# Audio tower on one core: another order in the first group, scores one iteration ahead there, and the last group's router work behind gate and up

**Profiler page.** One profiled execution on the slowest core, in us unless ns is written; L12 is line 12 of the kernel. 1 busy time (PEld: TensorE's weight loads), 2 busy tenths in 40 slices (PEclk: granted clock), 3 DMA queues, 4 the chain that ended last, 5 costly groups with the idle time before them and its releaser, 6 DMA issues.

```text
span 2168.4 us, 60171 instructions
## 1 busy us (share of the span) xinstructions
PE 2133.9 (98%) x18714; PEld 2035.9 (94%) x18714; DVE 1807.3 (83%) x5498; ACT 1347.9 (62%) x5245; POOL 778.3 (36%) x1178
## 2 busy tenths in 40 slices
PE   6999999999999999999999999999999999999998
PEld 6899999999999999999999999999999999999998
DVE  6788888888888888888888888888888888888876
ACT  5666755566755567655667555666556676556672
POOL 3233333243433343332434333433333333324323
PEclk8999999999999999999999999999999999999999
DMA  7100111100111101111001111011110011110000
GB/s 197 32 24 21 37 37 37 32 17 25 37 37 37 32 6 36 37 37 32 21 21 37 37 37 32 16 26 37 37 34 25 17 34 37 37 32 22 14 26 11
DMA packets 61086, 72.39 MB, mean 33 GB/s; under 512 B 14661, under 2 KB 47161, under 8 KB 61041
## 3 DMA queue, kind: packets, MB, share of 16 engines
q1 hardware_dynamic: 51537, 63.10, 10.8%
q0 software_dynamic: 8928, 8.42, 1.7%
q10 hardware_dynamic: 576, 0.30, 0.1%
HBM read 28.89 MB, written 8.55 MB: 17 GB/s over the span
## 4 chain that ended last, share of the span: by engine, by line
PE 95%; DVE 1%; ACT 1%; issue 1%; DMA 1%; POOL 0%; ACTq 0%; POOLq 0%; DVEq 0%
PE ps L515 28%; PE ps L533 15%; PE ps L443 14%; PE ps L446 8%; PE ps L466 7%; PE ps L474 7%; PE ps L491 7%; PE ps L550 5%; PE ps L551 2%; PE ps L406 2%; PE ps L388 1%; ACT p L672 1%; PE ps L398 0%; DMA h<-in_x_dram,idx 0%; DMA score<-in_L_tok_b_dram 0%
## 5 line engine op out<-in xcount | busy, mean ns | idle before, releaser
L1274 POOL TENSOR_TENSOR h_lo<-th,h_hi 128x348 fp32r<-128x348 f32 x384 | 356.0, 945 | 460.0 <-ACT h_hi L691 459.0
L515 PE MATMUL ps<-yT,w_hi 128*128 128x348 f32 x1536 | 495.7, 323 | 0.0
L672 ACT ACTIVATE p<-ps,nmx 87x87 f32<-87x87 f32 x1536 | 489.4, 337 | 7.5 <-DVE nmx L918 6.1
L515 PE MATMUL ps<-yT,w_rest 128*128 128x348 f32 x1536 | 369.8, 322 | 0.0
L533 PE MATMUL ps<-w_down,h_hi 128*116 128x384 f32 x1152 | 329.4, 351 | 0.0
L672 ACT ACTIVATION_READ_ACCUMULATOR p<-ps,nmx 87x1 f32 x1536 | 322.3, 210 | 0.0
L515 PEld LDWEIGHTS ps<-yT,w_hi 128*128 128x128 f32 x1536 | 291.8, 190 | 0.0
L515 PE MATMUL ps<-yT,w_lo 128*128 128x348 f32 x768 | 277.2, 361 | 8.8 <-DVE th L940 7.5
L1213 POOL DMA_INDIRECT h<-in_x_dram,idx x93 | 122.7, 1319 | 416.2 <-issue 390.1
L515 PEld LDWEIGHTS ps<-yT,w_rest 128*128 128x128 f32 x1536 | 269.8, 189 | 0.0
L660 ACT ACTIVATE qk<-ps 128x348 f32<-128x348 f32 x288 | 132.6, 460 | 183.7 <-PE ps L443 183.6
(11 more groups left out here) (145 smaller groups left out, 4904.0 us busy)
## 6 DMA issues: line engine op xcount, KB each, us to landing
v<-vt SPq DMA_DIRECT2D x64, 240.0 KB
xt<-in_x_dram SPq DMA_DIRECT2D x32, 336.0 KB
v<-vt SPq DMA_DIRECT2D x64, 144.0 KB
out_dram<-acc SPq DMA_DIRECT2D x31, 252.0 KB
v<-vt SPq DMA_DIRECT2D x64, 48.0 KB
v<-vt SPq DMA_DIRECT2D x64, 39.0 KB
v<-vt SPq DMA_DIRECT2D x64, 30.0 KB
h<-in_x_dram,idx POOLq DMA_INDIRECT x93, 4.0
```

The lines of the kernel that those rows point to most:

```text
L515: last = mm(dst, w[:, c0:c0 + 128], yT[:, xk, :], start=(k == 0), stop=(k == 4))
L672: af(p[:, u % 2, b, :], ps[0:KEEP, u % 2, b * KEEP:(b + 1) * KEEP], ACT.Exp, scale=-1.0, bias=nmx[:, u // 2 % 2, u % 2, b:b + 1], accum_ou ...
L1274: q.tensor_tensor(h_lo[:, c, :], th[:, c % 4, :], h_hi[:, c, :].bitcast(F32), ALU.subtract).then_inc(S["h_los"], 1)
```

**Timings so far.**

| | us |
|---|---|
| median of 3 runs | 2169.42 (2165.77 to 2170.08) |
| the profiled execution | 2170.2, span 2168.4 |
| PE, PEld busy | 2133.9 (98%), 2035.9 (94%) |
| DVE, ACT, POOL busy | 1807.3 (83%), 1347.9 (62%), 778.3 (36%) |
| granted clock of TensorE, mean | 0.994 of full speed |

**Computes.**

```python
def reference(x, ...):                       # x: 128 x 125 x 192, float32
    h = _L0_tok_ref(x, gamma, beta, w, b)    # layernorm, score = xn.w + b, keep the 87 best of 125 tokens, in order of score
    h = h + _L0_attn_ref(_layernorm(h), w_qkv, w_out, b_out)   # 12 heads of 64, softmax(q k / 8) v, projected to 192
    h = h + _L0_ffn_ref(_layernorm(h), ...)
    return h

def _L0_ffn_ref(x, ...):                     # I = 384, 3 routed experts, the best 2 weighted, and a shared one
    shared_out = (silu(x @ shared_gate) * (x @ shared_up)) @ shared_down
    routing_probs = sigmoid(x @ router_w + routing_bias)
    scores, indices = top_k(routing_probs, 2)
    combine_w = (one_hot(indices, 3) * (scores / scores.sum(-1))[..., None]).sum(-2)
    out_e = (silu(x @ routed_gate[e]) * (x @ routed_up[e])) @ routed_down[e]
    return shared_out + (out_e * combine_w).sum(e)
```

**Change tried.** The constants are loaded by SyncE after the first tokens and before the weights, not by ScalarE. The first group's moments are taken by VectorE straight from PSUM, and ScalarE copies all three tiles. VectorE's low rows of the first weight piece come ahead of the ranking; the third piece is split before the second group is centred and its scores are made; the second group's ranking rows come at projection block 9 and its masks inside the first step. In the first step the scores of iteration k+1 are made in iteration k, odd ones in banks 5 and 6. The warming counts change. For the last group the router's dot products, exponential and weights stand inside the gate and up loop.

```diff
@@ -191,7 +191,7 @@
 
 
 
-        names = """ld_const ld_again x_again_pe h_here ld_bias ld_w0 ld_w1 ld_w2 ld_x st_out ld_small wo_hi wo_lo
+        names = """ld_const w_hi_only ld_again x_again_pe h_here ld_bias ld_w0 ld_w1 ld_w2 ld_x st_out ld_small wo_hi wo_lo
             c_ident c_mask c_neg c_gw c_bw c_s0 c_rw w_his w_los e_his e_los_d e_los_p e_rows ld_e0 ld_e1 ld_e2 ld_e3
             f_bn f_aggr f_negmu f_eps f_rstd f_xc f_dot f_scale f_score f_bc f_rank f_rk f_mask
             f_sel f_row f_idx ld_h ld_v hbs
@@ -212,6 +212,10 @@
             c, k = divmod(n - NV, 2)
             return OC * k + c
 
+
+        def score_bank(g, k):
+
+            return GU0 + 1 if g.reg is None and g.off == 0 and k % 2 else 0
 
         DVE_OUT = [n for n in range(NPR) if n % 4 == 3]
         ACT_OUT = [n for n in range(NPR) if n % 4 != 3]
@@ -318,6 +322,10 @@
                                          vt[lo - t * TT + r0:lo - t * TT + r1, t, :]).then_inc(S["ld_v"], 16)
 
             load_x(Group(None))
+            bcast(gw[:, :], gamma, "ld_const")
+            bcast(wrow, tok_w, "ld_const")
+            bcast(brow, beta, "ld_const")
+            sp.dma_start(score0[:, 1:2], tok_b.partition_broadcast(128)).then_inc(S["ld_const"], 16)
             load_piece(0)
             for lo, hi in row_pieces(N):
                 sp.dma_start(x_again[lo:hi], x[0:GB].rearrange("b n d -> n b d")[lo:hi]).then_inc(S["ld_again"], 16)
@@ -446,7 +454,7 @@
                             last = mm(dst, xT[:, xk, TT * t:TT * (t + 1)], w[:, c0:c0 + VH],
                                       start=(k == 0), stop=(k == 4))
                     last.then_inc(S["prj"], 1)
-                    if n == 5 and rows is not None:
+                    if n == (9 if g.reg is None and g.off == 0 else 5) and rows is not None:
                         rank_rows(rows)
                     if n == 12 and experts is not None:
                         experts_to_features(experts)
@@ -456,14 +464,18 @@
             def scores(g, k):
 
                 copied(pe, g, NV + 2 * k + 1)
+                bk = score_bank(g, k)
                 if k == 0:
                     wait(pe, S["yev_d"], g + -1, 2, 1)
+                elif g.reg is None and g.off == 0:
+                    copied(pe, g, NPR - 1)
+                    pe.wait_ge(S["sexp"], 2 * HU * (k - 1)) if k > 1 else None
                 else:
                     wait(pe, S["sexp"], g, HU * UNITS, 2 * HU * k)
                 for b in range(GB):
                     for odd in range(2):
                         rows, cols = slice(DH * odd, DH * (odd + 1)), slice(KEEP * b, KEEP * (b + 1))
-                        last = mm(ps[0:KEEP, odd, cols], qk[rows, k, cols], qk[rows, OC + k, cols], start=True, stop=True)
+                        last = mm(ps[0:KEEP, bk + odd, cols], qk[rows, k, cols], qk[rows, OC + k, cols], start=True, stop=True)
                 last.then_inc(S["s_pe"], 1)
 
             def transpose_p(g, u):
@@ -559,8 +571,10 @@
 
             def step(g, ffn, nxt, nxt2, attn=True):
                 for k in range(PH + 1):
-                    if attn and 0 < k < PH:
+                    if attn and ffn and 0 < k < PH:
                         scores(g, k)
+                    if attn and not ffn and k == 0:
+                        scores(g, 1)
                     if nxt and k == 0:
                         select(g + 1)
                     if attn and k >= 1:
@@ -575,8 +589,10 @@
                             down(g + -1, 1)
                     if attn and k >= 1:
                         transpose_p(g, 2 * k - 1)
+                    if attn and not ffn and 0 < k < PH - 1:
+                        scores(g, k + 1)
                     if attn and not ffn and k >= 1:
-                        keep_warm(5)
+                        keep_warm(3)
                     if ffn:
                         gate_up(g + -1, 2 * k + 1, attn) if k < PH else down(g + -1, 2)
                         if k == PH:
@@ -601,13 +617,14 @@
 
             pe.wait_ge(S["c_ident"], 2)
             first = Group(None)
-            keep_warm(6)
+            pe.wait_ge(S["ld_x"], 16 * X_MOVES)
+            keep_warm(14)
             rank_rows(first)
-            keep_warm(10)
+            keep_warm(14)
             kept_tokens()
-            keep_warm(10)
+            keep_warm(13)
             tokens_to_features(first)
-            keep_warm(5)
+            keep_warm(3)
             project(first, first + 1, None)
             step(first, False, True, True)
             step(first + 1, True, True, True)
@@ -625,7 +642,7 @@
             def split_weights(k):
 
                 act.wait_ge(S[f"ld_w{k}"], 16 * 3)
-                af(w_hi[:, qkv_columns(k)], raw_piece(k, 0), ACT.Copy)
+                af(w_hi[:, qkv_columns(k)], raw_piece(k, 0), ACT.Copy).then_inc(S["w_hi_only"], 1)
                 af(w_rest[:, qkv_columns(k)], raw_piece(k, 1), ACT.Copy).then_inc(S["w_his"], 1)
 
             def split_experts(m):
@@ -669,7 +686,7 @@
                 if u >= 2:
                     wait(act, S["t_pe"], g, UNITS, u - 1)
                 for b in range(GB):
-                    af(p[:, u % 2, b, :], ps[0:KEEP, u % 2, b * KEEP:(b + 1) * KEEP], ACT.Exp, scale=-1.0,
+                    af(p[:, u % 2, b, :], ps[0:KEEP, score_bank(g, u // 2) + u % 2, b * KEEP:(b + 1) * KEEP], ACT.Exp, scale=-1.0,
                        bias=nmx[:, u // 2 % 2, u % 2, b:b + 1], accum_out=psum[:, u % 4, b:b + 1]).then_inc(S["sexp"], 1)
 
             def copy_pT(g, u):
@@ -721,6 +738,8 @@
                         exponentials(g, 2 * k + 1)
                     if ffn and k < PH:
                         tanh_gate(g + -1, 2 * k + 1)
+                    if not attn and k == 4:
+                        router_exp(g + -1)
                     if ffn and k >= 1:
                         high_hidden(g + -1, 2 * k - 1)
                     if ffn and k < PH:
@@ -750,24 +769,21 @@
                 if nxt:
                     for n in ACT_OUT[10:]:
                         projected(g + 1, n)
-                if attn:
+                if attn and nxt:
                     router_exp(g)
 
-            act.dma_start(gw[:, :], gamma.partition_broadcast(128)).then_inc(S["ld_const"], 16)
-            act.dma_start(wrow, tok_w.partition_broadcast(128)).then_inc(S["ld_const"], 16)
-            act.dma_start(brow, beta.partition_broadcast(128)).then_inc(S["ld_const"], 16)
-            act.dma_start(score0[:, 1:2], tok_b.partition_broadcast(128)).then_inc(S["ld_const"], 16)
             first = Group(None)
             centre(first)
             split_weights(0)
+            for t in range(NT):
+                act.wait_ge(S["x_bn"], t + 1)
+                af(h[:, t, :], bank(GU0 + t, TT, D), ACT.Copy).then_inc(S["h_here"], 1)
             split_weights(1)
-            act.wait_ge(S["x_again_pe"], 1)
-            af(h[:, 0, :], bank(4, TT, D), ACT.Copy).then_inc(S["h_here"], 1)
             rest_twice(first, "x")
             features(xT, 0, 1, S["xt_pe"], first, S["xev_a"])
             features(xT, 1, 2, S["xt_pe"], first, S["xev_a"])
+            split_weights(2)
             centre(first + 1)
-            split_weights(2)
             for i, n in enumerate(ACT_OUT):
                 projected(first, n)
                 if 2 <= i < 11:
@@ -787,9 +803,19 @@
 
             def split_low(k):
 
+                split_low_rows(k)
+                split_low_rest(k)
+
+            def split_low_rows(k):
+
+                dve.wait_ge(S["w_hi_only"], k + 1)
+                cols = qkv_columns(k)
+                v.tensor_tensor(w_lo[:, cols], raw_piece(k, 0), w_hi[:, cols].bitcast(F32), ALU.subtract)
+
+            def split_low_rest(k):
+
                 dve.wait_ge(S["w_his"], k + 1)
                 cols = qkv_columns(k)
-                v.tensor_tensor(w_lo[:, cols], raw_piece(k, 0), w_hi[:, cols].bitcast(F32), ALU.subtract)
                 v.tensor_tensor(w_rest[D2:2 * D2, cols], raw_piece(k, 1)[D2:2 * D2, :],
                                 w_rest[D2:2 * D2, cols].bitcast(F32), ALU.subtract).then_inc(S["w_los"], 1)
 
@@ -915,7 +941,8 @@
                 wait(dve, S["s_pe"], g, PH, k + 1)
                 if k >= 2:
                     wait(dve, S["sexp"], g, HU * UNITS, 2 * HU * (k - 1))
-                v.tensor_reduce(nmx[:, k % 2, :, :], ps[0:KEEP, 0:2, 0:HU * KEEP].rearrange("q o (a m) -> q o a m", a=HU),
+                bk = score_bank(g, k)
+                v.tensor_reduce(nmx[:, k % 2, :, :], ps[0:KEEP, bk:bk + 2, 0:HU * KEEP].rearrange("q o (a m) -> q o a m", a=HU),
                                 AX_X, ALU.min).then_inc(S["snmx"], 1)
 
             def normalise_weights(g, u):
@@ -1019,13 +1046,10 @@
                 features_low(yT, (0, 2), S["yev_a"], g, S["yev_d"])
                 combine(g + -1, 10)
                 combine(g + -1, 11)
-                for t in range(NT):
-                    router_dots(g, t)
-                router_logits(g)
 
```

(39 more changed lines are left out.)

**After the run.** The edit hardly moved the run time (-0.24%).

| | before | after |
|---|---|---|
| median of 20 runs, us | 2170.12 (2165.77 to 2172.55) | 2164.24 (2160.73 to 2168.92) |
| ratio, 95% interval | | 0.9976 (0.9970 to 0.9982) |
| profiled execution: span, us; mean granted clock | 2168.4; 0.994 | 2163.1; 0.995 |

What follows compares the result with a forecast made beforehand. TensorE was taken as the limit in the middle of the run, with savings only at the two ends where it waits: 4 + 2.5 + 5.5 = 12 us, from 2169.4 to about 2157.5 us, range 2153 to 2163.

Steps and rivals of the forecast that it cites:

- The start: Up to the first exponentials: constants ahead of weights, statistics from PSUM, faster reciprocal root, earlier ScalarE copies; 4 us saved.
- The first attention: First step's attention: scores made one iteration ahead leave the chain, with fewer warming multiplications; 2.5 us saved.
- The last group: Run's end: router products behind gate and up remove TensorE's 3.19 us pause and slower matmuls after it; 5.5 us saved.
- The feared other side: First projection's 90 matmuls at low clock, 11 us more, gather waits eating attention's gain: about 2171 us; same 0.05, slower 0.02.

Runs made afterwards that it cites:

- more warming: The changed kernel with five warming matmuls instead of three in each iteration of the first attention; 2164.25 us, ratio 0.9979.
- the moments later: The changed kernel with VectorE's wait for the second group's gathered rows and two tiles' moments one iteration later in the first step; 2164.60 us, ratio 0.9979.

**Why the prediction was wrong in size, step by step.**

The forecast was 12 us less, to 2157.5; the time fell by 5.9, to 2164.24, outside the stated range of 2153 to 2163. The direction was right and so was the reading that only the two ends of the run matter: between the first and the last output projection lay 2035.1 us before and 2034.5 after. The main cause of the measured gain is the last group: taking its router work out of TensorE's way removed a pause of 3.19 us, and its stretch from the last output projection to the end fell from 51.2 us (48.7 in an execution in which the clock held) to 46.3. The kernel with this part alone took 2165.71 us, 2.9 less than the kernel before beside it, a ratio of 0.9989 (0.9979 to 0.9998). With the first group's part alone the ratio was 0.9997 (0.9988 to 1.0006): no gain that the runs can show, though one of up to some 2.5 us would fit. So the timed runs place about half of the gain in the last group; the traces place nearly all of it there.

**The start, forecast at 4 us: failed.** In the traces the first exponentials began at 47.28 in place of 46.66 (47.08 and 47.06 in a second trace of the new start and of the old). Single terms of it were right: GpSimd's reciprocal root fell from 1.56 to 0.86 us, and the first projection began at 27.45 in place of 28.73. Three others missed.
- The constants ahead of the weights were to bring the scores 1.5 us sooner and leave 0.6 behind VectorE's low split. The scores were ready only 0.7 us sooner (VectorE had the last constant at 8.64, before at 9.31). The first weight piece, now issued behind the constants (from 3.62 us and not 1.79), came later (ScalarE split it at 11.72, not 10.87), the low split waited for it, and the ranking began at 13.47, before at 13.34.
- TensorE then paused 2.2 us, the clock fell, and the twelve token matmuls took 3.59 us in place of 2.22.
- ScalarE was to begin its copies sooner because it splits the third weight piece first. That piece had not landed: it is loaded only after the token choice, ScalarE stood 3.56 us until 29.91, and the copies began at 32.78, as before. The forecast gave this load no landing time; in the kernel before ScalarE never stood for it. With the piece loaded earlier, the copies began at 31.13 and the exponentials at 46.43. There the first projection's 30 matmuls took 7.03 us, in part at the lower clock, but taking that away alone gains nothing: in a second kernel with the piece early the clock held there, TensorE stood 1.14 us for VectorE's copies instead, and the exponentials began at 46.50. With TensorE's pauses filled as well, the token matmuls took 2.22 us again and the exponentials began at 44.63.

**The first attention, forecast at 2.5 us: mostly failed.** It took 35.0 us in place of 35.5. (In traces of the two parts alone: 35.7 with the new order, 36.5 with the old.) The scores were made ahead, but two other limits took their place. The gathered rows, which come by DMA, landed no sooner: at 57.98 us, in two traces of the old order at 56.52 and 57.52, while the masks, now inside the step, put off the first gather's issue from 47.85 to 50.22. VectorE stood 3.26 us for them, in the old order 0.71 and 2.23; the prediction named this wait and priced it too low. With the wait one iteration later the attention took 31.5 us in a trace. And the clock over 50 to 80 us was 0.77 on average, where it had been 0.90.

**What stays open.** The third piece early, the gather issued early, more warming, the moments later, and two of these together with and without the pauses filled: every one of these kernels had a ratio between 0.9973 and 0.9980. The traces show the waits, and that taking them away moves the landmarks by 1 to 4 us; no run shows that it moves the median. The run-to-run scatter of the clock is as large as what was looked for. So the waits and the clock are seen to take time in the traces, but the share of each in the missing 6 us of the median is not settled.

**The last group, forecast at 5.5 us: right in mechanism, too large in size.** The two terms were 3.2 us for the pause and 2.3 for the lower clock behind it (matmuls of 0.49 in place of 0.32 over 5 us come to only 1.7; the two traces with and without the low clock differ by 2.5). The stretch fell by 4.9 us between the two traces. But the 2.3 us are not in every execution: in a run with the old last group and the new first one the same pause of 3.19 us left the clock at full, and the stretch took 48.7 us, only 2.5 more than with the router's work moved. A new wait also took back 0.65 us: VectorE stands 1.95 us for GpSimd's router sums before it can finish the last hidden chunk, and the down projection stands for VectorE.

**The feared other side** was a lower clock through all of the first projection. It came in part, in some executions: the worst trace had 1.8 us of it over the first 30 matmuls, and in a like start without it the exponentials began no sooner (46.50 against 46.43).

**What to carry to other kernels.**

Before counting a gain from an earlier consumer, ask when its data land: a load or gather that never ended a wait before has no visible slack in the trace, and becomes the wait as soon as the work ahead of it shrinks. A term read from a lower clock is worth only as much as the clock falls in the typical execution; one profile shows one draw. When the scatter of single runs is several microseconds, compare the code's stretches at a like clock and believe the interval of the medians, not the landmark of one trace.

**What the runs showed of the hardware that was not expected.**

- The same pause of TensorE does not always end in the same clock. After 3.19 us the clock fell in the kernel before (0.50 in the next five microseconds) and held in a kernel that had the first group's part of the change and the old last group (1.00). In the start, a pause of 2.20 us ended at the lower clock after the change (token matmuls 3.59 us), while one of 2.70 us, in a kernel that differed from it only in an earlier gather of the second group's rows, did not (2.21 us). The Trainium skill, page "TensorE: Matmul & The Clock Gate", section "Part 1: The HAM clock gate", says that a hardware block sets the rate by how busy the array has been recently; the traces agree that pauses matter, and show that they do not decide alone.
- The same holds in the middle of the run. After a wait of 2.17 us for VectorE that ended at 1498.36 the clock fell (0.67 over 1500 to 1510 us) in the kernel with the third weight piece loaded early, the moments late and TensorE's first pauses filled; after the same wait of 2.14, 2.19 and 2.11 us in three other traces it stayed at 1.00.
- An indirect load that is issued sooner need not land sooner by as much: 3.2 us earlier at the issue became 1.1 us at the landing, beside the other loads of the start (DMA share 0.86 over 40 to 50 us).
- VectorE's own work grew when the rows landed and GpSimd began its splits: the scaling of the weights took 1.37 us in place of 0.52. The Trainium skill, page "GPSIMD Engine Reference", section "1. Specifications", says that the SBUF interfaces are shared with VectorE and that instructions with two SBUF inputs contend; the 1.37 us agree. The old last group had the same: one of its nine router products took 1.58 us in place of 0.35, beside a GpSimd addition of 1.47 us, 1.2 us more on the way to TensorE's pause of 3.19.
